# TensorE leaves out implied waits in the middle batches of the transformer layers

## The edit

The functions that write TensorE's list get a flag `full`. It is true in the first batch (i = 0) and in the drain (i of 24 and more), and there all waits stand as before. In batches 1 to 23 the waits under the flag are left out: each asks for a count that another wait of TensorE, together with the order in which the other engine does its list, already guarantees. The products, their order, the other engines' lists and all signals stay. Counted from the diff, some 55 waits a batch go.

```
@@ -1055,9 +1055,9 @@
         def _(pe):
             pe.wait_ge(cleared, 2)
 
-            def turn_x(i, t):
-
-                if t == 0:
+            def turn_x(i, t, full):
+
+                if t == 0 and full:
                     wait(pe, yd, i - NB + 1)
                 pe.transpose(OB[1][:, 0:P], y_cols(i, t * P, P), ident[:, :]).then_inc(xt_mm, 1)
 
@@ -1066,20 +1066,22 @@
                 pe.transpose(OB[1][:, P:2 * P], xT[:, WIN + t * P:WIN + (t + 1) * P], ident[:, :])
                 pe.transpose(OB[1][:, 2 * P:3 * P], xT[:, t * P:(t + 1) * P], ident[:, :]).then_inc(xw_mm, 1)
 
-            def project(i, t, j):
+            def project(i, t, j, full):
 
                 g = NT * i + t
                 if j == 0:
-                    wait(pe, xt_ev, g + 1)
+                    if full:
+                        wait(pe, xt_ev, g + 1)
                     if t == 0:
                         wait(pe, wa_ld, attn_ready(i // NB))
-                wait(pe, rot, 4 * g + j - 1)
+                if j >= 2 or full:
+                    wait(pe, rot, 4 * g + j - 1)
                 if j < 2:
                     wait(pe, z_act, 2 * (g - 4) + j + 1)
                 pe.matmul(PJ[j % 2][:, :], xT[:, WIN + t * P:WIN + (t + 1) * P],
                           cols(W, i, WSZ, O_QKV + 512 * j, 512), start=True, stop=True).then_inc(qk_mm, 1)
 
-            def turn_qk(i, t, j):
+            def turn_qk(i, t, j, full):
 
                 g = NT * i + t
                 if j < 2:
@@ -1087,16 +1089,18 @@
                     wait(pe, z_dve, 2 * (g - 3) + j + 1)
                 else:
                     pe.wait_ge(normd, 2 * g + j - 1)
-                wait(pe, tr_ev, 4 * g + j - 1)
+                if j >= 2 or full:
+                    wait(pe, tr_ev, 4 * g + j - 1)
                 for q in range(4):
                     last = pe.transpose(TR[j % 2][:, q * P:(q + 1) * P], qk[:, t % 2, j, q * P:(q + 1) * P],
                                         ident[:, :])
                 last.then_inc(tr_mm, 1)
 
-            def mask_scores(i, t):
-
-                g = NT * i + t
-                pe.wait_ge(tr_ev, 4 * g + 4)
+            def mask_scores(i, t, full):
+
+                g = NT * i + t
+                if full:
+                    pe.wait_ge(tr_ev, 4 * g + 4)
                 wait(pe, p_exp, 2 * g)
                 for w in range(NWIN):
                     for e in range(2):
@@ -1120,14 +1124,15 @@
                 if pairs[-1] == PAIRS - 1:
                     last.then_inc(s_mm, 1)
 
-            def mix(i, t):
+            def mix(i, t, full):
 
                 g = NT * i + t
                 if live(i, t, -3):
                     pe.wait_ge(rot, 4 * (g + 3) + 4)
                 if live(i, t, -2):
                     pe.wait_ge(tr_ev, 4 * (g + 2) + 4)
-                pe.wait_ge(xw_ev, g + 1)
+                if full:
+                    pe.wait_ge(xw_ev, g + 1)
                 pe.wait_ge(ptd, g + 1)
                 for back in range(2):
                     for w in range(NWIN):
@@ -1136,12 +1141,14 @@
                                          pT[rows, :, 1 - back, :], start=back == 0, stop=back == 1)
                 last.then_inc(z_mm, 1)
 
-            def attend(i, t, f, fold):
-
-                g = NT * i + t
-                wait(pe, z_act, 2 * (g + 1))
+            def attend(i, t, f, fold, full):
+
+                g = NT * i + t
+                if full or not (f or fold):
+                    wait(pe, z_act, 2 * (g + 1))
                 wait(pe, z_dve, 2 * (g + 1))
-                wait(pe, resid, g)
+                if full:
+                    wait(pe, resid, g)
                 if i % NB == 0 and t == 0:
                     pe.wait_ge(vo_ev, NB * (i // NB + 1))
                 if f:
@@ -1153,12 +1160,13 @@
                                      stop=h == HEADS - 1)
                 last.then_inc(wo_mm, 1)
 
-            def turn_values(layer, piece, g):
+            def turn_values(layer, piece, g, full):
 
                 n = NB * layer + piece
                 wait(pe, wa_ld, attn_ready(layer))
-                wait(pe, resid, g - 4)
-                wait(pe, vo_ev, n)
+                if full:
+                    wait(pe, resid, g - 4)
+                    wait(pe, vo_ev, n)
                 for k in range(2):
                     c = O_QKV + 2 * INNER + (2 * piece + k) * P
                     last = pe.transpose(OB[0][:, k * P:(k + 1) * P], cols(W, NB * layer, WSZ, c, P), ident[:, :])
@@ -1174,21 +1182,24 @@
                                          start=True, stop=True)
                 last.then_inc(fm_mm, 1)
 
-            def turn_xn(i, g):
+            def turn_xn(i, g, full):
 
                 pe.wait_ge(xnd, i + 1)
-                wait(pe, xw_ev, done(g))
+                if full:
+                    wait(pe, xw_ev, done(g))
                 for t in range(NT):
                     last = pe.transpose(OB[1][:, t * P:(t + 1) * P], xn[:, t, :], ident[:, :])
                 last.then_inc(xn_mm, 1)
 
-            def expand(i, k, g):
+            def expand(i, k, g, full):
 
                 n = FCH[k][1]
-                pe.wait_ge(xn_ev, i + 1)
-                wait(pe, xw_ev, done(g))
-                wait(pe, resid, done(g - 4))
-                wait(pe, gtd, 3 * i + k)
+                if k == 0 or full:
+                    pe.wait_ge(xn_ev, i + 1)
+                if full:
+                    wait(pe, xw_ev, done(g))
+                    wait(pe, resid, done(g - 4))
+                    wait(pe, gtd, 3 * i + k)
                 if k == 0:
                     wait(pe, wf_ld, 16 * FFN_DMAS * (i // NB))
                 for s, bank in ((1, OB[0]), (0, OB[1])):
@@ -1196,10 +1207,11 @@
                     last = pe.matmul(bank[0:n, :], ffn_weights(i)[:, c:c + n], hT[:, :], start=True, stop=True)
                 last.then_inc(ga_mm, 1)
 
-            def contract(i, g):
-
-                pe.wait_ge(gtd, 3 * i + 3)
-                wait(pe, xw_ev, done(g))
+            def contract(i, g, full):
+
+                if full:
+                    pe.wait_ge(gtd, 3 * i + 3)
+                    wait(pe, xw_ev, done(g))
                 for t in range(NT):
                     for k, (_, n) in enumerate(FCH):
                         n += k == 2
@@ -1208,44 +1220,46 @@
                                          stop=k == 2)
                 last.then_inc(y2_mm, 1)
 
-            turn_x(0, 0)
+            turn_x(0, 0, True)
 
             def slot(i, t):
                 g = NT * i + t
                 f, fold = ffn_at(i, t), fold_at(i, t)
+                full = not 1 <= i < BATCHES
                 for j in range(4):
                     if live(i, t, 2) and j == 0:
-                        mask_scores(*lagged(i, t, 2))
+                        mask_scores(*lagged(i, t, 2), full)
                         scores(*lagged(i, t, 2), (0, 1, 2, 3))
                     if live(i):
-                        project(i, t, j)
+                        project(i, t, j, full)
                     if live(i, t, 2) and j == 0:
                         scores(*lagged(i, t, 2), (4, 5, 6, 7))
                     if t == 2 and j == 0 and live(i - 2):
-                        turn_xn(i - 2, g)
+                        turn_xn(i - 2, g, full)
                     if live(i, t, 1):
-                        turn_qk(*lagged(i, t, 1), j)
+                        turn_qk(*lagged(i, t, 1), j, full)
                     if fold and j == 0:
-                        turn_values(*fold, g)
+                        turn_values(*fold, g, full)
                     if fold and j == 1:
                         fold_values(*fold)
                     if t == 1 and j == 1 and live(i - 3):
-                        contract(i - 3, g)
+                        contract(i - 3, g, full)
                     if f and j == 1:
-                        expand(*f, g)
+                        expand(*f, g, full)
                 if live(i, t, 4):
-                    attend(*lagged(i, t, 4), f, fold)
+                    attend(*lagged(i, t, 4), f, fold, full)
                 if f:
                     pe.wait_ge(gtd, 3 * f[0] + f[1] + 1)
                 if t == 1:
                     wait(pe, yd, i - 2)
                 if live(i):
-                    wait(pe, xw_ev, g)
+                    if full:
+                        wait(pe, xw_ev, g)
                     if live(i, t, -1):
-                        turn_x(*lagged(i, t, -1))
+                        turn_x(*lagged(i, t, -1), full)
                     turn_windows(i, t)
                 if live(i, t, 3):
-                    mix(*lagged(i, t, 3))
+                    mix(*lagged(i, t, 3), full)
 
             pipeline(slot)
```

## The computation

```
for i in range(6):
    x = attn_layer(shift_tokens(x), Wqkv[i], q_scale[i], k_scale[i], Wo[i]) + x
    x = ffn_layer(shift_tokens(x), ln_g[i], ln_b[i], W1[i], b1[i], W2[i], b2[i]) + x

def attn_layer(x, ...):               # 16 heads of 64, windows of 32 that also see the window before
    q, k, v = split(x @ Wqkv)         # 128 -> 3 x 1024
    q = l2norm(q) * qs;  k = l2norm(k) * ksc
    q, k = rotate(q), rotate(k)       # tables of cos, sin and scale
    out = local_attention(q, k, v)    # masked softmax over 64 keys
    return out @ Wo

def ffn_layer(x, ...):                # 128 -> 2 x 341 -> 128
    a, gate = split(layernorm(x) @ W1 + b1)
    return a * gelu(gate) @ W2 + b2
```

## Where the time went without the edit

| | before |
|---|---|
| median of 3 runs, us | 2101.74 |
| the profiled execution: time, us | 2099.42 |
| its span, us | 2097.6 |
| TensorE busy | 1892.1 us, 90% |
| ScalarE busy | 1619.1 us, 77% |
| VectorE busy | 1597.6 us, 76% |
| GpSimd busy | 1371.9 us, 65% |
| mean granted TensorE clock | 0.987 |

### One profiled run, no edit

How to read it: one execution, slowest core, us unless ns; L and a number is a source line. 1 busy time by engine, 2 the same in 40 slices (tenths; PEclk the granted TensorE clock), 3 DMA queues, 4 the chain that set the end, 5 groups by cost and what they waited for, 6 DMA issues and landing times. The chain is left out here.

```text
span 2097.6 us, 61517 instructions
## 1 busy us (share of the span) xinstructions
PE 1892.1 (90%) x23634; PEld 1268.4 (60%) x23634; DVE 1597.6 (76%) x3047; ACT 1619.1 (77%) x4069; POOL 1371.9 (65%) x2364
## 2 busy tenths in 40 slices
PE   5899999679999999999999999999999999999984
PEld 4456655446666666666666666666666666666662
DVE  5566777578888888787887778788788888878862
ACT  3676666267888888888888888888888888888884
POOL 0565565288777767777777766777666777777750
PEclk9899999899999999999999999999999999999998
DMA  4200000100001000010000010000100000000000
GB/s 126 76 1 1 1 1 1 42 2 6 4 17 49 7 2 7 17 48 5 4 7 17 7 43 7 7 17 2 48 7 7 4 16 7 7 7 2 7 7 25
DMA packets 53049, 35.20 MB, mean 17 GB/s; under 512 B 35716, under 2 KB 48392, under 8 KB 51992
## 3 DMA queue, kind: packets, MB, share of 16 engines
q1 hardware_dynamic: 50152, 29.00, 4.8%
q10 hardware_dynamic: 2608, 2.26, 0.3%
HBM read 23.88 MB, written 1.09 MB: 12 GB/s over the span
## 5 line engine op out<-in xcount | busy, mean ns | idle before, releaser
L1398 DVE TENSOR_TENSOR b_rot<-bank,tab 128x1024 f32<-128x1024 f32 x384 | 467.3, 1218 | 298.0 <-ACT b_sq L1276 290.1
L1543 POOL TENSOR_TENSOR b_qk<-b_rot 128x512 f32<-128x512 f32 x384 | 487.0, 1278 | 10.6 <-DVE b_rot L1398 9.9
L1304 ACT ACTIVATE b_pr<-bank,b_nb,b_rn 128x64 f32<-128x64 f32 x1536 | 460.5, 405 | 3.7 <-POOL b_nb L1580 2.6
L1079 PE MATMUL bank<-W,b_xT 128*128 128x512 f32 x768 | 403.9, 608 | 9.9 <-ACT b_xT L1262 1.6
L1152 PE MATMUL bank<-b_vo,b_zT 128*128 128x128 f32 x3072 | 363.5, 277 | 10.0 <-ACT b_gel L1312 3.4
L1152 PEld LDWEIGHTS bank<-b_vo,b_zT 128*128 128x128 f32 x3072 | 350.4, 192 | 25.2 <-issue 25.2
L1276 ACT ACTIVATE b_sq<-bank 128x512 f32<-128x512 f32 x384 | 229.8, 598 | 166.8 <-PE bank L1079 164.2
L1556 POOL TENSOR_TENSOR b_nt<-b_rn 128x32 f32<-128x32 f32 (+2 forms) x294 | 70.8, 241 | 353.0 <-DVE b_rn L1428 337.6
L1092 PEld LDWEIGHTS bank<-ident,b_qk 128*128 128x128 f32 x1536 | 185.1, 141 | 164.7 <-issue 149.1
L643 POOL TENSOR_TENSOR pr<-pr,rinv 128x128 f32<-128x128 f32 (+3 forms) x256 | 175.1, 721 | 141.5 <-DVE rinv L866 141.5
L1092 PE MATMUL bank<-ident,b_qk 128*128 128x128 f32 x1536 | 234.9, 275 | 5.8 <-POOL b_qk L1572 4.8
(11 more groups left out here) (175 smaller groups left out, 3046.4 us busy)
## 6 DMA issues: line engine op xcount, KB each, us to landing
W<-in_L_ffn_Wqkv SPq DMA_DIRECT2D x6, 1536.0 KB, 7.0
bias<-bias_rows SPq DMA_DIRECT2D x4, 1024.0 KB, 9.7
W<-in_L_ffn_Wo SPq DMA_DIRECT2D x6, 512.0 KB, 7.0
b_xs<-y SPq DMA_DIRECT2D x24, 128.0 KB
b_xs<-y SPq DMA_DIRECT2D x24, 127.0 KB
out<-x SPq DMA_DIRECT2D x4, 256.0 KB, 2.5
WF<-in_L_ffn_W SPq DMA_DIRECT2D x3, 341.0 KB
b_WF_odd<-in_L_ffn_W SPq DMA_DIRECT2D x3, 341.0 KB
```

What stands on the lines that cost most here:

```text
L1079: pe.matmul(PJ[j % 2][:, :], xT[:, WIN + t * P:WIN + (t + 1) * P], cols(W, i, WSZ, O_QKV + 512 * j, 512), start=True, stop=True).then_inc( ...
L1304: last = act.activation(pr[:, t % 2, q, e, :], SC[e][:, 2 * WIN * q:2 * WIN * (q + 1)], ACT.Exp, bias=nb[:, e, q:q + 1], scale=rn[:, t, h: ...
L1398: dve.tensor_tensor(rot2[:, j, :, :].rearrange("p k (h d) -> p k h d", d=DH), PJ[j % 2][:, :].rearrange("p (h d) -> p h d", d=DH).unsqueez ...
L1543: pool.tensor_tensor(halves(qk[:, t % 2, j, :]), halves(rot2[:, j, 0, :]), halves(rot2[:, j, 1, :])[:, :, ::-1, :], ALU.add).then_inc(adde ...
```

## Forecast, written ahead of the run

The prediction took TensorE and ScalarE to drive each other in a ring, 17.6 us a slot. Savings of 1.5 x 0.03 us x 92 slots, about 4 us, taken from 2101.7 gave 2098 us, range 2082 to 2104 us.

## Measured

Change in run time: -0.63%.

The changed kernel takes 2089.83 us (median of 5 runs, 2088.53 to 2093.06), the kernel before 2102.37 us on the same chip (5 runs, 2098.17 to 2104.23). The ratio is 0.9937, 95% interval 0.9925 to 0.9950: 12.5 us or 0.6% less. In a later measurement it was 2088.82 against 2103.58 us, ratio 0.9930 (0.9917 to 0.9943). The mean granted TensorE clock was 0.987 in the profiled execution before and 0.985 after, so the clock is not the reason.

A forecast was written before the change was run, and what follows sets the result against it.

The forecast's parts named there:

- The kept wait decides, so the removed one ahead of the mask costs nothing: At the mask: exponentials end 1213.05, mask starts 1213.19, so the removed wait was passed earlier and passing it costs no time.
- 0.14 us from the exponentials' end to the mask's start: At the mask, and likewise from GELU to output product: 0.14 us taken as the time of a real release.
- Most places are column-bound and the mask has 0.98 us of idle time, so little can come through in a slot: Savings before the mask go first into its idle time; one or two places a slot show, about 0.03 us each.
- the 4 us that the prediction added up: Projection and transpose starts inside a slot: 1.5 x 0.03 us x 92 slots saved, about 4 us.
- way to slower: Earlier TensorE starts reorder ScalarE and VectorE meetings or move instruction loads into projections: about 0.1 us a slot more, 2111 us.
- That the change moved block ends out of the scores: Rival framed after the result: removing instructions shifted TensorE's code block ends, so fewer fall in the scores; no chance given.
- That each satisfied wait costs its share: Rival framed after the result: every satisfied wait costs a little, the gain spread over all 713 instructions; no chance given.
- The prediction's way to 2080 us: After the scores TensorE's sequencer is behind its array, so every removed wait brings a later start forward: near 2080 us.
- the likeliest case, 2098: Whole kernel: 2101.7 us less about 4 us gives 2098 us.

## Afterwards

### Why the size was wrong and the direction right

**The outcome and its cause.** The kernel became 12.5 us faster, 0.6%. The cause is where the wait that ends last sat. In the kernel before, TensorE's mask product waited for ScalarE's exponentials in a separate semaphore instruction, because a covered wait, written first, had the place on the mask's own weight load. With those two waits turned round, none left out and the list unchanged, the time fell by 0.4% (ratio 0.9960). With the same done at the first projection as well it fell by 0.8% (0.9918), at least the gain of the change (0.9930 beside it). Most of the time did not come back at the mask but some 3 us behind it, at ends of blocks of code: 2 pauses are left there of 15 with the mask's waits turned round, 4 in the changed kernel.

**"The kept wait decides, so the removed one ahead of the mask costs nothing": wrong, and the step that failed.** The kept wait does decide, but the removed one decided on which instruction it sat. With the removed wait left out at the mask alone, the kernel took 2093.87 in place of 2102.20 us. The prediction read 0.14 us from the exponentials' end to the mask's start as what a real release takes. It was 144 ns only because a separate instruction stood between. With the wait on the load it is 53 ns. The prediction had the number that gave it away and took it for a constant.

**"Most places are column-bound and the mask has 0.98 us of idle time, so little can come through in a slot": right for the slots without a pause.** In the trace of the kernel before, the step from product to product is 109 ns for the transposes of 128 columns (L1092) and 432 ns for the projections of 512 (L1079), medians: four times the columns, four times the step. The 0.09 us at the mask shortens none of their batches: four slots take 67.65 us with the mask's waits in either order. In the changed kernel they take 67.53 us, 0.12 us less, about 3 us in 23 batches. With the mask's covered wait put back into the changed kernel, 3.9 us of the gain stayed. This is close to the 4 us that the prediction added up from 1.5 places a slot at 0.03 us each, but that is luck in part. It comes from the first projection, which starts 0.09 us sooner in two slots of four, because there too the pacing wait came onto the instruction, and not from waits that are cheaper to pass.

**What the sum left out: code that comes late.** Some 8 to 9 us are pauses at the ends of 256-instruction blocks of TensorE's code in or just behind the scores. The kernel before had 15, with 7.5 us of idle time; the changed kernel 4 with 1.9; the kernel with only the mask's waits turned round 2 with 1.5. Idle time is only part of it: the steps from product to product across these ends add up to 12.8 us before, 4.5 us in the changed kernel, and 3.3 us with only the mask's waits turned round. The line for it was on the page before: the scores' 6.7 us of "issue" in a group that waits for nothing. The prediction named the list's instruction loads only as a way to slower.

**The mechanism.** That the separate instruction makes the pauses is shown: the same list, with two waits exchanged, has 2 in place of 15. That it does so by holding back the transfer of the next block is what the traces agree with. In the kernel before, 21 of the 27 transfers at ends in the scores started 0.7 to 1.5 us behind the start of the mask, and 6 ahead of it. With the waits turned round 18 started ahead of it, by 0.2 to 1.9 us. At no such end whose transfer started ahead of the mask is the step over 18 ns, in any of the kernels measured; the pauses in the scores are all among the others. What a separate instruction holds is seen in the records as far as TensorE's own work goes: none of the 1355 has a record behind it that starts sooner than 75 ns after it. What is not shown is whether TensorE's list is taken up past a load that waits, which instruction asks for a block, and why some late transfers cost 0.1 us and others 1 us. The blocks are 256 records long by this trace (every pause at the same count modulo 256, 16.4 KB a transfer). Behind the mask, where 64 score products and their 64 weight loads run in 0.86 us, twice, 15 of 27 ends cost a pause in the kernel before.

**The rivals.** That the change moved block ends out of the scores is refuted: 27 such ends before, 28 after, and 2 pauses in place of 15 where no end was moved. That each satisfied wait costs its share is refuted for the most part: leaving out one wait in 14 a slot, the mask's, gave 8.3 of the 12.5 us, and the other 621 separate instructions, gone without it, 3.9 us. The whole gain was then reached with no instruction taken out, by turning round the waits at the mask and at the first projection. The prediction's way to 2080 us, in which every removed wait brings a later start forward, needs a gain that goes with the number of waits, and did not come. Its way to slower, 0.1 us a slot more, did not come either.

**The range.** 2082 to 2104 us held 2089.8; the likeliest case, 2098, was a third of the gain. That the range held is owed to its width: its sum had no term for late code, which made some two thirds of the gain.

### What to carry to other kernels

When an instruction has several waits, find in the trace which one ends last, and see that it sits on the instruction itself and the others in the separate semaphore instruction. In this kernel that was settled by the order in which they are written: all 1317 loads of the layers with a wait carry the first. Turning two waits round at the mask left the list as long as it was (61517 instructions on the page) and gave 9.1 us; doing it at the first projection too gave the whole gain. The profile before showed the fault in two ways: the mask's weight load, whose 135.3 us of idle time are put down to "issue" although its product starts 144 ns behind ScalarE's end in 73 of 91 slots, and 15 pauses without a releaser in the dense run of small score products. In this kernel removing covered waits helped where it freed that place, and no gain elsewhere was seen.

### What the runs showed of the hardware

- From the end of ScalarE's last exponential to TensorE's next product: 53 ns when the wait is on the weight load, 144 ns when it is in a separate semaphore instruction (medians of some 70 slots each). The separate instruction starts 38 ns behind that end and the load 76 ns after it; with the wait on the load, the load starts 51 ns behind that end. From ScalarE's copy of the mixed values to the projection it is 53 and 144 ns as well.
- Behind none of the 1355 separate semaphore instructions in the layers of the kernel before does a record of TensorE start sooner than 75 ns after it.
- TensorE paused in the middle of a list without branches (its one branch record stands at 2091.5 us, behind the layers), where a block of 256 instructions ends, in or just behind a run of 128 score products with their weight loads: steps of up to 1.0 us in the kernel before. There 15 of 27 such block ends cost a pause, and 2 of 27 when the wait for the exponentials was on the mask's weight load.
- Where the transfer of code started ahead of the mask's first product, no such end cost a pause: 6 ends in the kernel before, 18 with the waits turned round, 17 in the changed kernel.
